# Splitting a dense tower's weights and first inputs one period earlier, and weaving its units into the last tile's outer products

### What is the reference?

```python
e = jnp.stack([tbl_0[ids[:, 0]], ..., tbl_38[ids[:, 38]]], axis=1)      # (2048, 39, 16)
def _L0_rec_ref(input, W0, W1):                 # two layers, 128 rows each
    x0 = input; h = input; outs = []
    for W in (W0, W1):
        Wr = W[:, :, 0].reshape(Hout, x0.shape[1], Hk)
        h = jnp.einsum('bfd,bqd,hfq->bhd', x0, h, Wr)
        outs.append(h)
    return jnp.sum(jnp.concatenate(outs, axis=1), axis=2)
h = jnp.concatenate([z, dense_ctx], axis=1)     # 256 + 16 columns
h = jnp.maximum(h @ W_top1 + b_top1, 0.0)       # 272 x 512
h = jnp.maximum(h @ W_top2 + b_top2, 0.0)       # 512 x 256
y = h @ W_top3                                  # 256 x 1
```

### What does the change do?

The split weights, the split inputs and the staged dense columns get storage of their own, or storage whose first owner (one-hot matrices, small ids, small tables, the transposed embeddings) is finished by then. The weights and chunk 0's input are split in period 15 (half steps 18 to 25). In period 16 the units begin at half step 4 instead of 7, one per half step up to the end of the period; the last tile's transposes take half steps 4 to 7, its outer products come two to a half step in 8 to 15, and its layer 2 comes in three parts in 17 to 19. The input of a later chunk is split after unit 3 of the chunk before it, which has its units 4 and 5 after that, and unit 6 of a chunk comes just before unit 4 of the next. The four units left run after period 16. The number of matmuls stays as it was.

```diff
+MLP_FROM = 4
+MLP_INPUT_AT = (18, 20, 22, 24)
+HT_LAST_AT = (4, 5, 6, 7)
+G_LAST_AT = (8, 8, 9, 9, 10, 10, 11, 11, 12, 12, 13, 13, 14, 14, 15, 15)
+L2_LAST_AT = (17, 18, 19)
...
+        with ExitStack() as until:
+            def early(name, shape, dt):
+                return until.enter_context(nc.sbuf_tensor(name, shape, dt))
+
+            OH = early("OH", [P, KT, OH_HALF, P], BF16)
+            idxb = early("idxb", [P, NS * P], I32)
+            TP = early("TP", [P, KT, NS, D, 3], BF16)
+            idxs = early("idxs", [P, NS * P], I16)
+        WT1H = sb("WT1H", [P, 2, TOP1], F32R)
+        WT1L = sb("WT1L", [P, 2, TOP1], F32R)
+        with nc.sbuf_tensor("WT1", [P, 2, TOP1], F32) as WT1:
+            pass
+        ZTL = sb("ZTL", [P, 2, BC], F32R)
+        ZTH = sb("ZTH", [P, 2, BC], F32R)
+        DT = sb("DT", [DROWS, BC], F32R)
+        place_of_idxs = sb("place_of_idxs", [P, NS * P], I16)
+        XT = sb("XT", [NSPLIT, 2, P, D], BF16)
+        DS = XT[0:DROWS, 0, :, :].rearrange("p b d -> p (b d)").bitcast(F32).rearrange("p (s b) -> p s b", s=2)
...
         def place(c, m):
             if m == UNITS - 1:
-                return UNITS * c + (UNITS if c < 2 else UNITS - 1)
-            return UNITS * c + m - (1 if m == 0 and 0 < c < 3 else 0)
+                return place(c + 1, 4) - 1 if c < NC - 1 else UNITS * NC - 1
+            return UNITS * c + m - (1 if 0 < c and m < 4 else 0)
 
         unit_at = {place(c, m): (c, m) for c in range(NC) for m in range(UNITS)}
+        last_from = 2 * STEPS - MLP_FROM
 
         def mlp_at(h):
 
-            u = h - MLP_FROM
-            return unit_at[u] if 0 <= u < 3 * UNITS else None
+            return unit_at[h - MLP_FROM] if h >= MLP_FROM else None
+
+        def ht_at(n):
+            return HT_LAST_AT if n == NT else HT_AT
+
+        def g_at(n):
+            return G_LAST_AT if n == NT else G_AT
...
             def dense(c):
                 if c < 2:
-                    sp.wait_ge(zl_done, STEPS * NT)
+                    sp.wait_ge(x1_filled, 2 * NT - 2)
                 else:
                     sp.wait_ge(zt_low, 2 * c - 2)
...
+                if n == NT - 1:
+                    sp.wait_ge(idxs_ready, NT)
+                    sp.dma_start(WT1[:, :, :], wt1[0:2 * P, :].rearrange("(t p) m -> p t m", p=P)).then_inc(s_wt1, 16)
                 if n >= 1:
                     spread(n - 1, 0)
                     spread(n - 1, 1)
                 if n + 2 < NT:
                     small_ids(n + 2)
+                if n == NT - 1:
+                    dense(0)
+                    dense(1)
                 if n >= 1:
                     spread(n - 1, 2)
                     spread(n - 1, 3)
-            sp.wait_ge(idxs_ready, NT)
-            sp.dma_start(WT1, wt1[0:2 * P, :].rearrange("(t p) m -> p t m", p=P)).then_inc(s_wt1, 16)
-            spread(NT - 1, 0)
-            spread(NT - 1, 1)
-            dense(0)
-            dense(1)
-            spread(NT - 1, 2)
-            spread(NT - 1, 3)
             dense(2)
-            store(0)
+            for quarter in range(4):
+                spread(NT - 1, quarter)
             dense(3)
-            for c in range(1, NC):
+            for c in range(NC):
                 store(c)
             sp.wait_ge(s_y, 16 * NC)
...
+            def high_w(half):
+                if half == 0:
+                    act.wait_ge(s_wt1, 16)
+                    act.wait_ge(oh_filled, 2 * NT)
+                A(WT1H[:, half, :], WT1[:, half, :], ACT.Copy).then_inc(s_top, 1)
+
             def mlp_input(c):
                 if c >= 1:
                     act.wait_ge(m_filled, place(c - 1, 3) + 1)
                 act.wait_ge(out1_done, 4 * c + 4)
                 act.wait_ge(l2_drained, 4 * c + 4)
-                if c == 0:
-                    act.wait_ge(z_used, 3 * CH * NT)
-                    act.wait_ge(s_wt1, 16)
-                    A(WT1H, WT1, ACT.Copy).then_inc(s_top, 1)
-                A(ZTH, ZT[:, :, c * BC:(c + 1) * BC], ACT.Copy).then_inc(zt_high, 1)
+                A(ZTH[:, :, :], ZT[:, :, c * BC:(c + 1) * BC], ACT.Copy).then_inc(zt_high, 1)
+
+            def dense_input(c):
                 act.wait_ge(s_dense[c % 2], 48 * (c // 2 + 1))
-                A(DT, DS[0:DROWS, c % 2, :], ACT.Copy).then_inc(zt_high, 1)
+                A(DT[:, :], DS[0:DROWS, c % 2, :], ACT.Copy).then_inc(zt_high, 1)
 
             def mlp(c, m):
                 u = place(c, m)
                 act.wait_ge(m_filled, u + 1)
                 out = unit_bank(u)
+                if c == 0 and m == 0:
+                    act.wait_ge(z_used, 3 * CH * NT)
                 if m < 4:
                     at_least(act, m_low, 4 * c + m - 1)
                     A(M1[:, m % 2, :], out, ACT.Relu, bias=B1[:, m:m + 1]).then_inc(m_drained, 1)
@@ -449,8 +475,9 @@
                 else:
                     at_least(act, s_y, 16 * c)
                     A(YS, out[0:1, :], ACT.Copy).then_inc(m_drained, 1)
-                if m == 4 and c < NC - 2:
+                if m == 3 and c < NC - 1:
                     mlp_input(c + 1)
+                    dense_input(c + 1)
...
+                    if n == NT - 1 and h in MLP_INPUT_AT:
+                        k = MLP_INPUT_AT.index(h)
+                        if k < 2:
+                            high_w(k)
+                        elif k == 2:
+                            mlp_input(0)
+                        else:
+                            dense_input(0)
+                    for g in range(NG):
+                        if 1 <= n and h == g_at(n)[g]:
+                            drain_g(t, g)
+                    if n == NT and h == L2_LAST_AT[-1]:
+                        out1(t)
+                        out2(t)
                     if n == NT and mlp_at(h):
                         mlp(*mlp_at(h))
-                    if n == NT + 1 and h == len(L2_AT) - 1:
-                        break
-            mlp_input(NC - 1)
-            for m in range(UNITS):
-                mlp(NC - 1, m)
+            for u in range(last_from, UNITS * NC):
+                mlp(*unit_at[u])
...
+            def low_w(half):
+                dve.wait_ge(s_top, 3 + half)
+                TT(WT1L[:, half, :], WT1[:, half, :], WT1H[:, half, :].bitcast(F32), ALU.subtract).then_inc(s_topl, 1)
+
             def mlp_input(c):
                 if c == 0:
-                    dve.wait_ge(z_used, 3 * CH * NT)
-                    dve.wait_ge(s_top, 3)
-                    TT(WT1L, WT1, WT1H.bitcast(F32), ALU.subtract).then_inc(s_topl, 1)
+                    dve.wait_ge(s_topl, 4)
                 dve.wait_ge(zt_high, 2 * c + 1)
-                TT(ZTL, ZT[:, :, c * BC:(c + 1) * BC], ZTH.bitcast(F32), ALU.subtract).then_inc(zt_low, 1)
+                TT(ZTL[:, :, :], ZT[:, :, c * BC:(c + 1) * BC], ZTH[:, :, :].bitcast(F32), ALU.subtract).then_inc(zt_low, 1)
+
+            def dense_input(c):
                 dve.wait_ge(zt_high, 2 * c + 2)
                 r = slice(LH, LH + DENSE)
                 TT(DT[r, :], DS[r, c % 2, :], DT[r, :].bitcast(F32), ALU.subtract).then_inc(zt_low, 1)
...
+                    if n == NT - 1 and h - 1 in MLP_INPUT_AT:
+                        k = MLP_INPUT_AT.index(h - 1)
+                        if k < 2:
+                            low_w(k)
+                        elif k == 2:
+                            mlp_input(0)
+                        else:
+                            dense_input(0)
...
+                if n == NT and mlp_at(h):
+                    if h == MLP_FROM:
+                        pe.wait_ge(z_done, uses(STEPS * NT))
+                    mlp(*mlp_at(h))
...
+                for g in range(NG):
+                    if 1 <= n and h == g_at(n)[g]:
+                        if g < 2:
+                            pe.wait_ge(ht_low, 4 * t + 3 + g)
+                        else:
+                            pe.wait_ge(g_drained, NG * t + g - 1)
+                        outer(t, g)
+                if n == NT and h in L2_LAST_AT:
+                    if h == L2_LAST_AT[0]:
+                        pe.wait_ge(g_drained, NG * NT)
+                    k = F // len(L2_LAST_AT) * L2_LAST_AT.index(h)
+                    layer2(t, k, k + F // len(L2_LAST_AT))
```

More of the change, by code:

```diff
@@ L71 @@
 PREPARE_AT = 12
-MLP_FROM = 7
+MLP_FROM = 4
[3 more added lines that the diff above has]
+L2_LAST_AT = (17, 18, 19)
 def pairs():
@@ L107, in dlrm @@
         idx = sb("idx", [P, NT, NBIG], I32)
-        idxb = sb("idxb", [P, NS * P], I32)
-        idxs = sb("idxs", [P, NS * P], I16)
         IOTA = sb("IOTA", [P, KT])
-        OH = sb("OH", [P, KT, OH_HALF, P], BF16)
-        TP = sb("TP", [P, KT, NS, D, 3], BF16)
         X = sb("X", [P, 2, NBIG * D])
         X3 = sb("X3", [P, D, 3, F], BF16)
-        XT = sb("XT", [NSPLIT, 2, P, D], BF16)
         Z = sb("Z", [P, 2 * NZ, NCOL])
@@ L155, in dlrm @@
         WTDS = ztflat[0:DROWS, wtdat:wtdat + TOP1]
-        ZTH, ZTL = ZH[:, 4:6, :], ZL[:, 4:6, :]
```

(45 more changed lines are left out.)

### Where does the old version spend its time?

The page is one execution under the profiler, slowest core; times in us unless marked ns, Lnnn a source line. Parts: engine busy times, 40 slices in busy tenths (PEclk is TensorE's granted clock), DMA queues, the critical chain, the costliest instruction groups (busy, mean ns, idle before and its releaser), DMA issues.

```text
span 911.6 us, 15345 instructions
## 1 busy us (share of the span) xinstructions
PE 807.3 (89%) x5710; PEld 650.6 (71%) x5710; DVE 584.0 (64%) x887; ACT 524.8 (58%) x1025; POOL 558.4 (61%) x500
## 2 busy tenths in 40 slices
PE   0175698999999999999999999999999999998997
PEld 0142477878787868787868787878787878877674
DVE  3465775777777776767676868585867676654212
ACT  3143655666657575747575757575756666645533
POOL 6777787777777777778777778777777200000000
PEclk9669798999999999999999999999999999999999
DMA  9201111011111111111111111111110100020000
GB/s 267 79 7 21 29 23 42 14 40 23 30 34 30 33 29 37 29 37 29 38 26 39 24 42 22 44 20 46 18 48 16 23 8 22 8 55 1 24 1 0
DMA packets 37622, 30.97 MB, mean 34 GB/s; under 512 B 17350, under 2 KB 34246, under 8 KB 37420
## 3 DMA queue, kind: packets, MB, share of 16 engines
q1 hardware_dynamic: 21676, 25.90, 9.9%
q0 software_dynamic: 15872, 4.09, 4.2%
HBM read 19.43 MB, written 0.01 MB: 21 GB/s over the span
## 4 chain that ended last, share of the span: by engine, by line
PE 58%; POOL 11%; DVE 9%; issue 6%; ACT 6%; SPq 5%; DMA 3%; ACTq 0%; DVEq 0%
PE side_b L757 13%; POOL X L347 11%; PE acc L713 7%; PE acc L714 6%; PE acc L715 6%; SPq L299 5%; PE ring L694 5%; DMA XB<-X 3%; DVE ZL L543 2%; ACT Z L362 2%; DVE OH L569 2%; PE side_a L751 2%; DVE ZH L535 2%; PE side_c L729 2%; PE side_c L721 2%
## 5 line engine op out<-in xcount | busy, mean ns | idle before, releaser
L347 POOL DMA_INDIRECT X<-tbl,idx x496 | 558.2, 1125 | 154.0 <-issue 150.9
L362 ACT ACTIVATE Z<-ring 128x512 f32<-128x512 f32 (+1 forms) x416 | 248.1, 598 | 107.5 <-PE ring L694 49.2
L535 DVE CAST ZH<-Z 128x1024 fp32r<-128x1024 f32 x192 | 135.0, 703 | 183.1 <-ACT Z L362 182.9
L543 DVE TENSOR_TENSOR ZL<-Z,ZH 128x1024 fp32r<-128x1024 f32 x192 | 233.6, 1217 | 1.4
L713 PE MATMUL acc<-ZH,W0H 128*128 128x512 f32 x384 | 222.5, 579 | 10.2 <-DVE ZL L543 10.1
L757 PEld LDWEIGHTS side_b<-G,W 128*128 128x128 f32 x1248 | 153.0, 192 | 8.2 <-issue 0.9
L694 PE MATMUL ring<-XT,SEL 117*128 117x512 bf16 x384 | 155.8, 408 | 0.0
L757 PE MATMUL side_b<-G,W 128*128 128x128 f32 x1248 | 154.0, 275 | 0.0
L714 PE MATMUL acc<-ZL,W0H 128*128 128x512 f32 x384 | 152.4, 397 | 0.0
L715 PE MATMUL acc<-ZH,W0L 128*128 128x512 f32 x384 | 152.4, 397 | 0.0
L713 PEld LDWEIGHTS acc<-ZH,W0H 128*128 128x128 f32 x384 | 76.2, 198 | 22.4 <-DVE ZL L543 19.3
(11 more groups left out here) (118 smaller groups left out, 1048.7 us busy)
## 6 DMA issues: line engine op xcount, KB each, us to landing
XB<-X SPq DMA_DIRECT2D x512, 20.0 KB
idxb<-sids SPq DMA_DIRECT2D x16, 512.0 KB
X<-tbl,idx POOLq DMA_INDIRECT x496, 5.5
W<-w1t SPq DMA_DIRECT2D x1, 2496.0 KB, 14.8
G<-sel SPq DMA_DIRECT2D x1, 526.5 KB
G<-w0a SPq DMA_DIRECT2D x1, 512.0 KB, 8.4
G<-w0b SPq DMA_DIRECT2D x1, 512.0 KB, 10.8
ZT<-wt SPq DMA_DIRECT2D x1, 512.0 KB, 11.3
```

The costliest lines, as they stand in the source:

```text
L347: nc.gpsimd.indirect_dma_start(out=X[:, t % 2, f * D:(f + 1) * D], out_offset=None, in_=tables[f], in_offset=bass.IndirectOffsetOnAxis(ap= ...
L362: A(Z[0:rows, zslots(g).start + k, :], ring[u % BANKS][0:rows, :], ACT.Square).then_inc(z_done, 1)
L535: nc.vector.tensor_copy(ZH[:, slots(g), :], Z[:, zslots(g), :]).then_inc(zh_done, 1)
L543: TT(ZL[:, slots(g), :], Z[:, zslots(g), :], ZH[:, slots(g), :].bitcast(F32), ALU.subtract).then_inc(zl_done, 1)
```

### How fast was the old version?

| | |
|---|---|
| median of three runs | 914.03 us (912.1 to 917.09) |
| profiled execution, its time | 913.4 us |
| its span | 911.6 us |
| TensorE (PE) busy | 807.3 us, 89% of the span |
| VectorE (DVE) busy | 584.0 us, 64% |
| ScalarE (ACT) busy | 524.8 us, 58% |
| GpSimd (POOL) busy | 558.4 us, 61% |

### Faster or slower?

Run time went down by 1.3%.

The changed kernel took 901.6 us (median of four runs, 900.17 to 903.24), the kernel before 913.14 us beside it (median of four, 912.1 to 917.09). The ratio is 0.9866 with a 95% interval of 0.9831 to 0.9902: 12 us faster, with 9 to 15 us inside the interval. The profiled execution took 903.24 us, its span is 901.4 us.

The account below looks back on a forecast made before the run. TensorE was taken to bound the last 90 us, so only its gaps (8.6 us) and low clock (about 1.7 us) could be gained: 914.0 - 10.1 + 1.0, about 905 us, with 902 to 909 in 8 of 10 cases.

Parts of the forecast that it names:

- That the gain is only gaps, and the low clock behind one: Last 90 us: no work is removed, so only TensorE's gaps and lost clock cycles return, together about 10 us.
- The term of the gaps, 8.6 us: TensorE's waits of 3.12, 1.55 and 3.60 us for split inputs and 0.37 us for layer 2's drain would go.
- The clock, 1.7 us: Behind the longest early gap, clock averages of 0.88 and 0.95 lose about 1.7 us, most of which should return.
- 1 us given back to closer packing: A 1 us loss at the outer products' late operand fetches and chunk 0's second layer, whose last operand drains late.
- Nothing charged for the splits in period 15: Splits moved into period 15 take slots the next tile's splits filled in earlier periods, so they cost nothing.
- The way to a slower end: Fetch stalls, a falling clock and delayed layer 1 squares lose 12 us against 10 gained: 916 us; slower had 0.04.

Follow-up runs that it names:

- the kernel with layer 2 last: The changed kernel, but the last tile's layer 2 in half steps 21 to 23 instead of 17 to 19: median 907.97 us, ratio 0.9917.

### Why was the prediction wrong: the direction held, the sum was short?

The measured time, 901.6 us, lies just under the forecast range of 902 to 909, and 3.4 us under the forecast 905.

**Main cause.** In the last 90 us TensorE stood still until the first splits of each chunk's input were written, and the change moves those splits ahead of their use. With the splits put back to their old places, and the last tile's layer 2 right before chunk 3 again, but the new storage and the rest of the closer lacing kept, these last 90 us (the tail) grew by 10.29 us of the 11.32 us that the change had taken from it, and the kernel took 0.9979 of the time before (0.9954 to 1.0004) instead of 0.9866.

**That the gain is only gaps, and the low clock behind one: right.** The tail has 415 matmuls in both kernels. Its time fell by 11.32 us, of which 8.77 us are idle time of TensorE; its listed waits for split inputs fell from 8.3 us to none.

**The term of the gaps, 8.6 us: too small, the step that failed.** It added the idle time of four waits (3.12, 1.55, 3.60 and 0.37 us). Three things were missing. A fifth wait, 0.43 us before the last layer of chunk 2, stood in the same timeline and was left out. Two shorter stops, before chunk 1's first matmul and in chunk 3's second layer, held 0.15 and 0.11 us of idle time; they have no bracket in the timeline, and TensorE's busy time in stretches of 3 us shows them (2.85 and 2.89). And a stop costs more than its idle time: putting back one wait of 2.12 us made the tail 2.36 us longer, and three waits of 2.94 us together made it 3.63 us longer, so about 0.24 us a stop. In a stream a matmul of 512 columns lasts 0.39 us but the next starts 0.23 us after it; at a stop that overlap is lost, and the first matmul behind it takes 0.47 us. Over the whole tail the same matmuls were busy for 2.55 us less after the change. Of this, 1.42 us is the low clock; the other 1.13 us, put down to the overlap of seven stops less one new one, makes about 0.2 us a stop. So the seven removed stops were worth 9.33 us of idle time and some 1.3 us of overlap: 10.7 us, where 8.6 us were forecast.

The Trainium skill, "TensorE: Matmul & The Clock Gate", section "Step-by-step: what each phase is for", says that the drain of one matmul overlaps the fill of the next and that an isolated one can't hide it. The traces agree: each stop cost about 0.2 us beyond its idle time.

**The clock, 1.7 us: right in kind, 0.3 us too large.** In the kernel before TensorE worked from 828.16 to 831.00 us at half clock, which cost 1.42 us. The clock had fallen some 0.6 us before that, while TensorE still waited (it averaged 0.93 from 825 to 828 us); the low clock of that part cost nothing, and the forecast's averages over 10 us counted it. The changed kernel has full clock all through the tail.

**1 us given back to closer packing: right in size, half right in place.** One stop of 0.57 us (about 0.8 us with its overlap) came at the last operand of chunk 0's second layer, one of the two places that the forecast gave for it. At the other, the fetches of the outer products' operands, nothing stalled.

**Nothing charged for the splits in period 15: slightly wrong.** That stretch takes 25.62 us in each of three kernels with the splits there, and 25.12 to 25.18 us in each of three without: 0.44 to 0.5 us.

In the tail the terms make 10.7 + 1.4 - 0.8 = 11.3 us, as measured; the overlap in them comes from the same stretches, so this sum is no test of its own. Less 0.44 us in period 15, the change is worth 10.9 us by the traces, where 9.1 were forecast. The forecast started from 914.03 us, the median of three runs, and with a fourth run that median is 913.14 us, so 0.9 us of the 12.4 us between 914.03 and 901.6 us lie in the start. The other 0.7 us are not shown by any row: single runs of the kernel before lie 5 us apart (912.1 to 917.09), those of the changed one 3 us, and the interval of the ratio allows 9 to 15 us. A range whose low end was 12.0 us under the median that it started from left too little for that.

**The way to a slower end.** The forecast gave one: late fetches that stall TensorE, a clock that falls behind each stall, and layer 1's squares held up by 3 us in period 15. The first two did not occur, and the third was at most 0.5 us.

### What carries over to other kernels?

Where one engine bounds a tail, add up its stops, the short ones too, and not only its idle time: each stop also costs the overlap of its two neighbours, read from the start-to-start distance of equal instructions in a stream (about 0.2 us a stop here). Work that only prepares operands belongs in the last stretch where its engines have room, in storage whose owner is already finished, at a price to be read there (0.5 us for 2.1 us of ScalarE's and 2.5 us of VectorE's work). Before trusting a cause, put back all its parts at once: here single parts lengthened the tail by 2 to 4 us, at or below what timing resolves, and all three together by 10 us.

### What did the runs show of the hardware?

The clock of TensorE is not a matter of a wait's length alone. A wait of 3.60 us before chunk 3 left the clock at 1.00 in the kernel before and in the kernel with layer 2 last, while the same wait in the kernel with all the splits put back was followed by a fall to 1.2 GHz, 1.2 us after TensorE had started again; and a wait of 3.12 us in the kernel before brought it down within the wait. The fall after the restart cost 1.71 us; the fall within the wait cost 1.42 us, as part of it lay in idle time. What decides between a fall and none was not tried, so the time of a tail with such waits can differ by 1.4 to 1.7 us in one place. In the changed kernel, without these waits, the clock stayed at 1.00 all through the tail.
